# Corner sums in two PSUM banks, and what shares PSUM with them: a deformable convolution with a mixture of experts on one core

## The chip, the core and the metric

The kernel runs on one core of a Trainium2 chip. The metric is the device time of one execution in microseconds (us). The engines are TensorE (PE; its weight loads stand apart as PEld), VectorE (DVE), ScalarE (ACT), GpSimd (POOL) and SyncE (SP). SP and POOL issue the DMAs; the indirect ones, in which a list of row numbers picks the rows in memory, are issued by POOL alone.

## The reference, cut to what matters

Everything is fp32. For a batch of 4 images of 64 x 64 pixels with 256 channels:

```
xn  = layernorm(x)                                     # over channels
off = conv3x3(xn, offset_kernel) + offset_bias         # 27 channels: 9 x (dy, dx), 9 masks
for each pixel and each of 9 taps:
    4 corners of xn around the shifted place, 4 weights w
    bil[tap] = sigmoid(mask) * sum_corner w * xn[corner]
x   = x + concat(bil) @ kernel(9*256 -> 256) + bias
t   = layernorm(x)
top 2 of 8 experts by softmax(t @ router)
x   = x + t + sum over the two: weight * (gelu(t @ w1[e] + b1[e]) @ w2[e] + b2[e])
```

## The kernel before

The 16384 pixels are 128 tiles of 128 pixels; four tiles are a super-tile (32 of them). Each engine runs its own program in which the work stands by slot number; engines meet through semaphores only. A slot is one tap of two tiles, so a super-tile has 18 slots, the gathers fill slots 0 to 575, and what follows them ends at slot 643. The order within a slot is the order of the code.

Ahead of slot 0 and up to slot 123 a first stage runs in steps (`stage_one`, four parts of a step to four slots): it normalizes a block, writes it to the corner tables in memory, and computes the offsets. The offset convolution is cut into row products on PE: for each tile three rows of the 3 x 3 window times two halves of the channels, 81 columns each (three horizontal shifts of 27), all in PSUM bank 5, line 871.

The corner sums run in every slot s:

- POOL issues two gathers (L436), one for each tile, each of 128 rows of 4 KB (the four corners of a pixel), into a ring of ten buffers, that is five slots. It waits until DVE has done slot s-5.
- ACT scales the first corner of each gathered buffer into `bil` in SBUF (L530), a ring of six slots.
- DVE adds the other three corners, six SCALAR_TENSOR_TENSOR of 256 columns (L823): gathered corner times a weight per partition, plus the running sum in `bil`, back into `bil`.
- PE transposes the four 128 x 128 pieces of slot s-1 into PSUM bank 2 or 3 (L981), ACT copies slot s-3 to SBUF as `bt` (L535), and PE multiplies slot s-3 by the convolution weights (`conv`, L897), adding up in banks 0 and 1. In one slot of PE, `conv(s-3)` stands ahead of the transposes of slot s-1.

From slot 96 on sorting and experts lie between: rows are scattered to their expert's place by POOL (L453), and each expert tile of 256 rows, one in 3.55 slots, goes in steps counted from its slot T: transposes at T (L971, bank 4), copy at T+1 (L556), first layer at T+2 (L953, bank 5), gelu at T+3 (L550), second layer at T+4 (L938 and L941, bank 6), copy `y` at T+5 (L539). POOL then fetches the results back (L467), and DVE adds them (L788). A group of four super-tiles is sorted at a time, so 72 slots hold 144 gathers, 32 scatters and 32 fetches. A table of numbers (`schedule`) gives each tile its slot.

An fp32 product of the code is two MATMUL rows in the trace.

## Time and profile before

| what | value |
|---|---|
| runs of the kernel before | 2658.32, 2654.53 and 2642.55 us, median 2654.53 us |
| the profiled execution | 2656.85 us, span of its instructions 2655.0 us |
| mean granted TensorE clock | 0.974 |
| busy share of the span | PE 90%, PEld 80%, DVE 72%, ACT 59%, POOL 71% |
| memory traffic | 869.62 MB by DMA, mean 328 GB/s |

The busy shares are means over stages that have different limits, so they are read stage by stage. POOL's share leaves out the 0.30 us that pass between two DMA issues; the views of waits call that time "issue".

### The profile page before, as it was taken

The page shows a single profiled execution, that of the slowest core. Times are in us where ns is not written, and L with a number is a line of the kernel's source. Part 1 is how long each engine was busy: PE and PEld are TensorE (multiplying, and loading weights), DVE is VectorE, ACT ScalarE, POOL GpSimd, SP SyncE. Part 2 cuts the span into 40 slices and gives each one's busy share as a digit, 9 for nine tenths or more (in the row PEclk, how much of TensorE's full clock was granted, in tenths as well). Part 3 has the DMA queues.
Part 4 walks back from the last instruction along what each step waited for, and adds up shares of the span by engine and source line. Part 5 has one row for each costly group of instructions (what it writes and reads, how often), then busy time and mean ns, then how long its engine had stood idle before and what let it go on. Part 6 is the DMA issues. An engine that isn't in the chain of part 4 may idle for free.

```text
span 2655.0 us, 48995 instructions
## 1 busy us (share of the span) xinstructions
PE 2383.2 (90%) x14726; PEld 2132.0 (80%) x14726; DVE 1903.9 (72%) x5488; ACT 1578.7 (59%) x3808; POOL 1873.8 (71%) x1735
## 2 busy tenths in 40 slices
PE   7899999968988998899998998999899988899895
PEld 7789898957977887778877887888778877799795
DVE  3689889867776788668786778678876778577212
ACT  3555555435655665556665666656656665477685
POOL 1555665777667777777777777777777777786545
PEclk9899999989999999999999999999999999999998
DMA  7999999989989999999999999999999998897565
GB/s 250 329 400 404 402 380 363 328 316 345 355 296 317 359 347 323 325 318 363 355 338 329 366 340 332 339 344 347 344 326 339 341 344 317 282 370 272 188 198 173
DMA packets 369424, 869.62 MB, mean 328 GB/s; under 512 B 49160, under 2 KB 178440, under 8 KB 368912
## 3 DMA queue, kind: packets, MB, share of 16 engines
q0 software_dynamic: 190464, 671.20, 70.0%
q1 hardware_dynamic: 177440, 193.70, 21.5%
q8 instruction: 126, 2.06, 0.3%
q10 hardware_dynamic: 1264, 1.59, 0.2%
q14 instruction: 130, 1.06, 0.1%
HBM read 724.43 MB, written 141.90 MB: 326 GB/s over the span
## 4 chain that ended last, share of the span: by engine, by line
POOL 31%; PE 19%; DMA 17%; DVE 15%; issue 12%; ACT 4%; ACTq 1%; SPq 0%; POOLq 0%; DVEq 0%
POOL arena L436 20%; DMA arena<-corner_table,plan_st 11%; DVE arena L823 8%; PE psum L897 7%; POOL usort L453 6%; DMA yg<-ysort,pos 5%; POOL yg L467 4%; PE psum L871 4%; PE psum L953 2%; PE psum L941 2%; PE psum L981 2%; DVE acc L788 1%; ACT tile_buf L550 1%; ACT arena L530 1%; ACTq L566 1%
## 5 line engine op out<-in xcount | busy, mean ns | idle before, releaser
L823 DVE SCALAR_TENSOR_TENSOR arena<-arena,plan_st 128x256 f32<-128x256 f32 x3456 | 1413.9, 479 | 430.3 <-ACT arena L530 426.9
L436 POOL DMA_INDIRECT arena<-corner_table,plan_st x1152 | 1258.7, 1093 | 453.8 <-issue 259.0
L897 PE MATMUL psum<-wc_sb,bt 128*128 128x256 f32 x4608 | 1139.6, 392 | 154.4 <-ACT bt L535 153.6
L897 PEld LDWEIGHTS psum<-wc_sb,bt 128*128 128x128 f32 x4608 | 859.2, 195 | 286.7 <-ACT bt L535 185.7
L530 ACT ACTIVATE arena<-arena,plan_st 128x256 f32<-128x256 f32 x1152 | 561.4, 506 | 671.8 <-DMA arena<-corner_table,plan_st 663.9
L981 PE MATMUL psum<-ident,arena 128*128 128x128 f32 x2304 | 355.3, 278 | 25.4 <-DVE arena L823 25.4
L981 PEld LDWEIGHTS psum<-ident,arena 128*128 128x128 f32 x2304 | 293.8, 144 | 93.1 <-DVE arena L823 34.4
L467 POOL DMA_INDIRECT yg<-ysort,pos x256 | 267.2, 1044 | 131.9 <-issue 72.4
L535 ACT ACTIVATE bt<-psum 128x512 f32<-128x512 f32 x576 | 334.6, 581 | 13.7 <-PE psum L981 12.8
L453 POOL DMA_INDIRECT usort<-arena,pos x256 | 274.6, 1073 | 92.9 <-issue 77.6
L941 PE MATMUL psum<-experts,tile_buf 128*128 x1312 | 331.6, 381 | 0.0
L953 PE MATMUL psum<-tile_buf,wcur 128*128 128x128 f32 x2624 | 320.9, 276 | 0.0
L953 PEld LDWEIGHTS psum<-tile_buf,wcur 128*128 128x128 f32 x2624 | 308.9, 192 | 2.5 <-issue 0.2
L788 DVE SCALAR_TENSOR_TENSOR acc<-yg,tw,acc 128x256 f32<-128x256 f32 x256 | 124.0, 485 | 216.1 <-ACT acc L573 121.4
L941 PEld LDWEIGHTS psum<-experts,tile_buf 128*128 128x128 f32 x1312 | 227.7, 192 | 22.2
L550 ACT ACTIVATE tile_buf<-psum,experts 128x128 f32<-128x128 f32 x656 | 187.8, 379 | 63.3 <-PE psum L953 63.2
L568 ACT ACTIVATE wcur<-experts 128x512 f32 x328 | 189.4, 629 | 52.5 <-issue 51.8
L871 PE MATMUL psum<-tile_buf,experts 128*128 128x81 f32 x1536 | 193.6, 286 | 1.4 <-ACT tile_buf L497 1.4
L871 PEld LDWEIGHTS psum<-tile_buf,experts 128*128 128x128 f32 x1536 | 190.2, 204 | 2.5 <-issue 2.3
L938 PE MATMUL psum<-biases,picked 128*128 128x256 f32 x328 | 139.1, 424 | 11.0 <-ACT tile_buf L550 10.8
L539 ACT ACTIVATE tile_buf<-psum 128x512 f32<-128x512 f32 x164 | 96.4, 588 | 29.1 <-PE psum L941 28.7
L971 PE MATMUL psum<-ident,xin 128*128 128x128 f32 x656 | 99.1, 274 | 5.2 <-issue 3.4
(102 smaller groups left out, 1441.7 us busy)
## 6 DMA issues: line engine op xcount, KB each, us to landing
xin<-usort SPq DMA_DIRECT2D x164, 256.0 KB, 6.6
ysort<-tile_buf SPq DMA_DIRECT2D x164, 256.0 KB
arena<-in_x SPq DMA_DIRECT2D x64, 512.0 KB, 9.7
corner_table<-arena SPq DMA_DIRECT2D x128, 256.0 KB, 7.4
arena<-corner_table,plan_st POOLq DMA_INDIRECT x1152, 6.9
out<-acc SPq DMA_DIRECT2D x128, 128.0 KB, 5.1
usort<-xin SPq DMA_DIRECT2D x40, 256.0 KB
experts<-in_wblk SPq DMA_DIRECT2D x1, 4108.0 KB, 15.7
```

What stands on the lines that cost most here:

```text
L436: pool.indirect_dma_start(ring[r], None, tables[s // BLOCKS], bass.IndirectOffsetOnAxis(ap=plan_st[:, v // HU, CORNERS, v % HU:v % HU + 1] ...
L453: pool.indirect_dma_start(usort[SORT_IN[gi]], bass.IndirectOffsetOnAxis(ap=pos[:, gi % NG, col + kk:col + kk + 1], axis=0), u[s % UR][:, t ...
L467: pool.indirect_dma_start(yg[:, n % NYG, kk, :], None, ysort[gi % NG], bass.IndirectOffsetOnAxis(ap=pos[:, gi % NG, col + kk:col + kk + 1] ...
L530: act.activation(bil[slot % BILS][:, t, :], ring[r][:, 0:C], ACT.Copy, scale=plan_st[:, v // HU, 0, v % HU:v % HU + 1]).then_inc(first_cor ...
L535: act.activation(bt[:, q % 2, :], psum[:, 2 + q % 2, :], ACT.Copy).then_inc(bt_done, 1)
L550: act.activation(hid[:, i % 2, n:n + ROWS].rearrange("p (q a) -> p a q", a=2), psum[:, bank(i, 5), n:n + ROWS].rearrange("p (a q) -> p a q ...
L823: dve.scalar_tensor_tensor(out=dst, in0=ring[(2 * slot + t) % RING][:, q * C:(q + 1) * C], scalar=plan_st[:, v // HU, q, v % HU:v % HU + 1 ...
L871: ins = pe.matmul(psum[:, 5, x * NV:(x + 1) * NV], uta[:, k, (2 * t + dy) * W:(2 * t + dy) * W + P], woff_sb[:, k, dy, :], start=dy == 0 a ...
L897: ins = pe.matmul(psum[:, h, t * C:(t + 1) * C], bt[:, q % 2, n:n + P], wc_sb[:, w:w + C], start=False, stop=k9 == TAPS - 1 and k == KC - ...
L941: ins = pe.matmul(dst, hid[:, i % 2, n:n + P], experts[:, bass.ds(first + W2_AT + k * C, C)], start=False, stop=k == KC - 1, skip_group_ch ...
L953: ins = pe.matmul(psum[:, bank(i, 5), n:n + ROWS].rearrange("p (a q) -> p a q", a=2), wcur[:, i % NW, h, k * C + m * P:k * C + (m + 1) * P ...
L981: ins = pe.transpose(psum[:, 2 + q % 2, n:n + P], bil[q % BILS][:, t, k * P:(k + 1) * P], ident[:])
```

## The change

From slot 129 on, when the first stage has left PSUM, the running sum of a slot lies in PSUM bank 3 (odd slots) or 6 (even slots): ACT writes the scaled first corner there, DVE adds corners one and two in place, and the third addition writes the finished sum to `bil` in SBUF. ACT's first corner of slot s now also waits until DVE has done slot s-2. To have two banks free, from slot 126 on all transposes go through bank 2 (so those of slot s-1 wait until ACT has copied slot s-2), and an expert tile's second layer goes to the bank of its first, bank 5 (so the next tile's first layer waits until `y` has been copied). ACT's copy to `bt` stands one slot earlier (`COPY_LAG = 2`), while `conv` stays where it was. The copy of `y` stands at T+4, behind the slot's other work. On PE the first layer moves behind the slot's `conv` and transposes. The row products of two neighbouring tiles that read the same rows become one product with 162 columns. Groups 1 to 6 start their tiles at least three slots after the last tile of the group before, which moves the last 44 tiles by two slots; the last slot is 645.

```diff
-LOAD, X_TURN, X_COPY, L1, PICK, GELU, L2, Y_COPY = -3, 0, 1, 2, 2, 3, 4, 5
+LOAD, X_TURN, X_COPY, L1, PICK, GELU, L2, Y_COPY = -3, 0, 1, 2, 2, 3, 4, 4
+COPY_LAG = 2
...
-        x = max(x + 1, scatter_slot[-1] + 4)
+        x = max(x + (3 if g < len(GROUPS) - 2 else 1), scatter_slot[-1] + 4)
...
 def bank(i, n):
-    return n if i < FIRST_LATE or i % 2 == 0 else {4: 2, 5: 3, 6: 0}[n]
+    if i < FIRST_LATE:
+        return {4: 4, 5: 5, 6: 5}[n]
+    return n if i % 2 == 0 else {4: 2, 5: 3, 6: 0}[n]
+IN_BANKS = PARTS * (BATCH * A_STEPS + OFFS_ADD + 1 - A_FIRST) + LAG + 2
+def turn_bank(q):
+    return 2 if q >= IN_BANKS - LAG else 2 + q % 2
+def sum_bank(q):
+    return 3 if q % 2 else 6
...
# ScalarE
+                            if slot == IN_BANKS:
+                                act.wait_ge(a_offev, BATCH * A_STEPS)
+                            if slot >= IN_BANKS + 2:
+                                act.wait_ge(stt, 6 * (slot - 1))
...
-                        act.activation(bil[slot % BILS][:, t, :], ring[r][:, 0:C], ACT.Copy,
+                        dst = psum[:, sum_bank(slot), t * C:(t + 1) * C] if slot >= IN_BANKS else bil[slot % BILS][:, t, :]
+                        act.activation(dst, ring[r][:, 0:C], ACT.Copy,
...
-                if 0 <= (q := slot - LAG) < SLOTS:
+                if 0 <= (q := slot - COPY_LAG) < SLOTS:
                     act.wait_ge(tr, q + 1)
                     at(act, conv_done, q - 1)
-                    act.activation(bt[:, q % 2, :], psum[:, 2 + q % 2, :], ACT.Copy).then_inc(bt_done, 1)
+                    act.activation(bt[:, q % 2, :], psum[:, turn_bank(q), :], ACT.Copy).then_inc(bt_done, 1)
...
# VectorE
-                            dst = bil[slot % BILS][:, t, :]
+                            sum_ = dst = bil[slot % BILS][:, t, :]
+                            if slot >= IN_BANKS:
+                                sum_ = psum[:, sum_bank(slot), t * C:(t + 1) * C]
+                                dst = sum_ if q < CORNERS - 1 else dst
                             dve.scalar_tensor_tensor(out=dst, in0=ring[(2 * slot + t) % RING][:, q * C:(q + 1) * C],
-                                                     scalar=plan_st[:, v // HU, q, v % HU:v % HU + 1], in1=dst,
+                                                     scalar=plan_st[:, v // HU, q, v % HU:v % HU + 1], in1=sum_,
...
# TensorE, row products
-                    for x, t in mine[0:2] if part == 1 else mine[2:]:
-                        for dy in range(3):
+                    for x in range(2) if part == 1 else range(2, many + 1):
+                        if x <= many:
+                            lo, hi = max(x - 1, 0), min(x + 1, many)
                             for k in range(KC):
...
+                        if x < many:
+                            for k in range(KC):
...
# TensorE, transposes of a slot, and the first layer, which moves behind them
-                    at(pe, bt_done, q - 1)
+                    at(pe, bt_done, q if q >= IN_BANKS - LAG else q - 1)
...
+                    if i <= FIRST_LATE:
+                        at(pe, y_done, i)
```

Three places show how the engines' programs move. The first is PE in a slot that has the first layer of an expert tile (slot T+2 of the eleventh tile): `L981`/`L1001` are the transposes, `L897`/`L929` is `conv`, `L953`/`L1014` the first layer. Before:

```order
L953 MATMUL psum<-tile_buf,wcur 128x128 [waits gelu,w1_done,x_copied]
L953 MATMUL psum<-tile_buf,wcur 128x128 x7
L897 MATMUL psum<-wc_sb,bt 128x256 [waits bt_done]
L897 MATMUL psum<-wc_sb,bt 128x256 x3
L981 MATMUL psum<-ident,arena 128x128 [waits bt_done,stt]
L981 MATMUL psum<-ident,arena 128x128 x3
```

Now:

```order
L929 MATMUL psum<-wc_sb,bt 128x256 [waits bt_done]
L929 MATMUL psum<-wc_sb,bt 128x256 x3
L1001 MATMUL psum<-ident,arena 128x128 [waits bt_done,stt]
L1001 MATMUL psum<-ident,arena 128x128 x3
L1014 MATMUL psum<-tile_buf,wcur 128x128 [waits gelu,y_done,w1_done,x_copied]
L1014 MATMUL psum<-tile_buf,wcur 128x128 x7
```

The first layer went from the front of the slot to its end, and waits for one more semaphore, `y_done`.

The second place is ACT in the slot T+4 of the tenth tile and the start of the next slot: `L530`/`L552` are the first corners, `L535`/`L557` the copy to `bt`, `L568`/`L586` the weights of the next tile (`wcur`), `L539`/`L596` the copy of `y`. Before:

```order
L568 ACTIVATE wcur<-experts 128x512
L530 ACTIVATE arena<-arena,plan_st 128x256 [waits g_ready0,tr]
L530 ACTIVATE arena<-arena,plan_st 128x256 [waits g_ready1]
L535 ACTIVATE bt<-psum 128x512 [waits conv_done,tr]
L539 ACTIVATE tile_buf<-psum 128x512 [waits y_out0,l2]
```

Now:

```order
L586 ACTIVATE wcur<-experts 128x512
L596 ACTIVATE tile_buf<-psum 128x512 [waits y_out0,l2]
L552 ACTIVATE psum<-arena,plan_st 128x256 [waits g_ready0,stt,tr]
L552 ACTIVATE psum<-arena,plan_st 128x256 [waits g_ready1]
L557 ACTIVATE bt<-psum 128x512 [waits conv_done,tr]
```

The copy of `y` moved ahead of the next slot's first corners, which now write PSUM and wait for DVE (`stt`) as well as for the gather (`g_ready`).

The third place is PE in the first stage, the third step: `L871` before, `L898` and `L903` now, are the row products; `L848`/`L873` are transposes and `L856`/`L881` the shift products. Before:

```order
L871 MATMUL psum<-tile_buf,experts 128x81 [waits a_vcopy,a_ut]
L871 MATMUL psum<-tile_buf,experts 128x81 x11
L848 MATMUL psum<-ident,arena 128x128 [waits a_ut,a_xn]
L848 MATMUL psum<-ident,arena 128x128 x3
L856 MATMUL psum<-tile_buf,ident 128x81 [waits a_vcopy]
L856 MATMUL psum<-tile_buf 128x81 x2
L871 MATMUL psum<-tile_buf,experts 128x81 x12
```

Now:

```order
L898 MATMUL psum<-tile_buf,experts 128x81 [waits a_vcopy,a_ut]
L898 MATMUL psum<-tile_buf,experts 128x81
L903 MATMUL psum<-tile_buf,experts 128x81 x2
L898 MATMUL psum<-tile_buf,experts 128x162 x2
L903 MATMUL psum<-tile_buf,experts 128x81 x2
L873 MATMUL psum<-ident,arena 128x128 [waits a_ut,a_xn]
L873 MATMUL psum<-ident,arena 128x128 x3
L881 MATMUL psum<-tile_buf,ident 128x81 [waits a_vcopy]
L881 MATMUL psum<-tile_buf 128x81 x2
L898 MATMUL psum<-tile_buf,experts 128x162 x2
L903 MATMUL psum<-tile_buf,experts 128x81 x2
```

A step of four tiles had 24 products of 81 columns; it now has 12 of 81 columns and 6 of 162.

## Rows read from the trace of the kernel before

**Rows 1.** The page, its first part: busy time, share and count of each engine.
```profile
span 2655.0 us, 48995 instructions
...
PE 2383.2 (90%) x14726; PEld 2132.0 (80%) x14726; DVE 1903.9 (72%) x5488; ACT 1578.7 (59%) x3808; POOL 1873.8 (71%) x1735
```

**Rows 2.** Windows: stretch, its length, busy time by engine, granted clock, DMA share, GB/s.
```profile
0.00:87.00 87.00, 68.08 (x458) 66.19 (x459) 29.69 (x131) 33.07 (x62) 10.98 (x18) 1.00 0.77 238
150.00:420.00 270.00, 261.51 (x1819) 243.06 (x1819) 236.60 (x745) 144.37 (x317) 169.85 (x156) 0.99 1.04 397
616.00:780.00 164.00, 154.58 (x939) 138.43 (x938) 130.03 (x366) 104.57 (x252) 112.61 (x96) 0.99 0.92 332
780.00:2340.00 1560.00, 1406.75 (x8301) 1237.07 (x8300) 1169.20 (x3252) 960.00 (x2330) 1217.88 (x1129) 0.98 0.95 337
2447.00:2655.00 208.00, 168.00 (x1146) 153.22 (x1144) 50.99 (x137) 144.42 (x406) 107.78 (x111) 0.94 0.61 187
```

**Rows 3.** Groups by line on POOL, 780 to 2340 us: busy, mean ns, idle before.
```profile
L436 POOL DMA_INDIRECT arena<-corner_table,plan_st x760 | 817.9, 1076 | 229.3 <-issue 174.8 <-DVE arena L823 54.5
L453 POOL DMA_INDIRECT usort<-arena,pos x188 | 205.4, 1093 | 57.3 <-issue 57.3
L467 POOL DMA_INDIRECT yg<-ysort,pos x160 | 173.7, 1086 | 48.8 <-issue 43.0 <-DVE acc L788 5.8
```

**Rows 4.** The same groups on POOL, 2460 to 2640 us.
```profile
L467 POOL DMA_INDIRECT yg<-ysort,pos x63 | 61.0, 968 | 62.4 <-DVE acc L788 31.6 <-issue 21.5 <-DMA ysort<-tile_buf 9.3
L453 POOL DMA_INDIRECT usort<-arena,pos x32 | 31.4, 981 | 24.7 <-PE psum L971 15.3 <-issue 9.4
```

**Rows 5.** Timeline, DVE and POOL at two places: start, length, instruction.
```profile
1403.68 0.88 DVE L823 SCALAR_TENSOR_TENSOR arena<-arena,plan_st 128x256 f32<-128x256 f32 x2
...
1404.11 1.25 POOL L436 DMA_INDIRECT arena<-corner_table,plan_st  x1 [0.30 <-DVE arena L823]
...
671.10 0.68 DVE L699 TENSOR_TENSOR arena<-psum,arena 128x512 f32<-128x512 f32 x1
...
671.45 0.94 POOL L436 DMA_INDIRECT arena<-corner_table,plan_st  x1 [1.90 <-DVE arena L823]
```

**Rows 6.** Timeline of POOL: the first and the last long issue between 780 and 2340 us.
```profile
844.19 2.47 POOL L436 DMA_INDIRECT arena<-corner_table,plan_st  x1 [0.30 <-issue]
...
2333.35 8.40 POOL L436 DMA_INDIRECT arena<-corner_table,plan_st  x1 [0.30 <-issue]
```

**Rows 7.** Waits between 780 and 2340 us: who waited for whom, total, times, longest.
```profile
ACT arena L530 <- DMA arena<-corner_table,plan_st: 530.5, 454, 4.4
...
PE psum L897 <- ACT bt L535: 121.0, 91, 4.1
```

**Rows 8.** Groups by line and form, whole span: prices on DVE and PE.
```profile
L823 DVE SCALAR_TENSOR_TENSOR arena<-arena,plan_st 128x256 f32<-128x256 f32 x3456 | 1413.9, 479 | 430.3 <-ACT arena L530 426.9
...
L897 PE MATMUL psum<-wc_sb,bt 128*128 128x256 f32 x4608 | 1139.6, 392 | 154.4 <-ACT bt L535 153.6
...
L953 PE MATMUL psum<-tile_buf,wcur 128*128 128x128 f32 x2624 | 320.9, 276 | 0.0
...
L774 DVE TENSOR_TENSOR scan<-scan,hot 128x256 f32<-128x256 f32 x7 | 3.0, 425 | 0.2
...
L772 DVE TENSOR_TENSOR scan<-psum,base_ 128x256 f32<-128x256 f32 x7 | 2.9, 416 | 0.0
```

**Rows 9.** Groups by line on PE, 0 to 87 us and then 87 to 540 us.
```profile
L871 PE MATMUL psum<-tile_buf,experts 128*128 128x81 f32 x352 | 53.5, 321 | 1.4 <-ACT tile_buf L497 1.4
...
L871 PE MATMUL psum<-tile_buf,experts 128*128 128x81 f32 x1186 | 140.5, 275 | 0.0
```

**Rows 10.** Waits between 616 and 780 us.
```profile
PE psum L897 <- ACT bt L535: 9.3, 6, 3.5
```

**Rows 11.** Timeline: the six sums of a slot on DVE, two first corners on ACT.
```profile
1402.09 2.46 DVE L823 SCALAR_TENSOR_TENSOR arena<-arena,plan_st 128x256 f32<-128x256 f32 x6 [1.91 <-ACT arena L530]
...
1404.48 0.92 ACT L530 ACTIVATE arena<-arena,plan_st 128x256 f32<-128x256 f32 x2
```

More of the change, by code:

```diff
@@ L527, in _ @@
                             at(act, tr, slot - BILS + 1)
+                            if slot == IN_BANKS:
+                                act.wait_ge(a_offev, BATCH * A_STEPS)
+                            if slot >= IN_BANKS + 2:
+                                act.wait_ge(stt, 6 * (slot - 1))
                         use, r = divmod(2 * slot + t, RING)
                         act.wait_ge(g_ready[r], 16 * use + 16)
-                        act.activation(bil[slot % BILS][:, t, :], ring[r][:, 0:C], ACT.Copy,
+                        dst = psum[:, sum_bank(slot), t * C:(t + 1) * C] if slot >= IN_BANKS else bil[slot % BILS][:, t, :]
+                        act.activation(dst, ring[r][:, 0:C], ACT.Copy,
                                        scale=plan_st[:, v // HU, 0, v % HU:v % HU + 1]).then_inc(first_corner, 1)
-                if 0 <= (q := slot - LAG) < SLOTS:
+                if 0 <= (q := slot - COPY_LAG) < SLOTS:
                     act.wait_ge(tr, q + 1)
                     at(act, conv_done, q - 1)
-                    act.activation(bt[:, q % 2, :], psum[:, 2 + q % 2, :], ACT.Copy).then_inc(bt_done, 1)
-                if (i := TILE_AT.get(slot - Y_COPY)) is not None:
-                    act.wait_ge(l2, i + 1)
-                    at(act, y_out[i % 2], 16 * (i // 2))
-                    act.activation(y[:, i % 2, :], psum[:, bank(i, 6), :], ACT.Copy).then_inc(y_done, 1)
+                    act.activation(bt[:, q % 2, :], psum[:, turn_bank(q), :], ACT.Copy).then_inc(bt_done, 1)
                 if (i := TILE_AT.get(slot - PICK)) is not None:
@@ L574, in _ @@
                                    scale=std1[:, s % KEPT, t:t + 1]).then_inc(acc_set, 1)
+                if (i := TILE_AT.get(slot - Y_COPY)) is not None:
+                    act.wait_ge(l2, i + 1)
+                    at(act, y_out[i % 2], 16 * (i // 2))
+                    act.activation(y[:, i % 2, :], psum[:, bank(i, 6), :], ACT.Copy).then_inc(y_done, 1)
                 for k in range(KC):
@@ L867, in stage_one @@
                         at(pe, a_vcopy, m)
-                    for x, t in mine[0:2] if part == 1 else mine[2:]:
-                        for dy in range(3):
+                    for x in range(2) if part == 1 else range(2, many + 1):
+                        if x <= many:
+                            lo, hi = max(x - 1, 0), min(x + 1, many)
                             for k in range(KC):
-                                ins = pe.matmul(psum[:, 5, x * NV:(x + 1) * NV], uta[:, k, (2 * t + dy) * W:(2 * t + dy) * W + P], woff_sb[:, k, dy, :],
-                                                start=dy == 0 and k == 0, stop=dy == 2 and k == KC - 1)
-                    if part == (3 if len(mine) > 2 else 1):
+                                ins = pe.matmul(psum[:, 5, lo * NV:hi * NV], uta[:, k, 2 * (t0 + x) * W:2 * (t0 + x) * W + P],
+                                                woff_sb[:, k, 2 if x == 0 else 1:2 if x == many else 3, :].rearrange("p d m -> p (d m)"),
+                                                start=x == 0 and k == 0, stop=x == many and k == KC - 1, skip_group_check=True)
+                        if x < many:
+                            for k in range(KC):
+                                pe.matmul(psum[:, 5, x * NV:(x + 1) * NV], uta[:, k, (2 * (t0 + x) + 1) * W:(2 * (t0 + x) + 1) * W + P], woff_sb[:, k, 0, :],
+                                          start=False, stop=False, skip_group_check=True)
+                    if part == (3 if many > 2 else 1):
                         ins.then_inc(a_vert, 1)
@@ L943, in _ @@
                     ins.then_inc(l2, 1)
-                if (i := TILE_AT.get(slot - L1)) is not None:
-                    pe.wait_ge(x_copied, i + 1)
-                    pe.wait_ge(w1_done, 2 * (i + 1))
-                    at(pe, gelu, 2 * KC * (same_banks_before(i) + 1))
-                    for h in range(2):
-                        for m in range(KC):
-                            n = m * TILE + h * ROWS
-                            for k in range(KC):
-                                rows = xt[:, i % 2, k * TILE:(k + 1) * TILE].rearrange("p (a h q) -> p h a q", a=2, h=2)[:, h]
-                                ins = pe.matmul(psum[:, bank(i, 5), n:n + ROWS].rearrange("p (a q) -> p a q", a=2),
-                                                wcur[:, i % NW, h, k * C + m * P:k * C + (m + 1) * P], rows, start=k == 0, stop=k == KC - 1)
-                    ins.then_inc(l1, 1)
                 if (i := TILE_AT.get(slot - X_TURN)) is not None:
@@ L980, in _ @@
                             n = k * 2 * P + t * P
-                            ins = pe.transpose(psum[:, 2 + q % 2, n:n + P], bil[q % BILS][:, t, k * P:(k + 1) * P], ident[:])
+                            ins = pe.transpose(psum[:, turn_bank(q), n:n + P], bil[q % BILS][:, t, k * P:(k + 1) * P], ident[:])
                     ins.then_inc(tr, 1)
+                if (i := TILE_AT.get(slot - L1)) is not None:
+                    pe.wait_ge(x_copied, i + 1)
+                    pe.wait_ge(w1_done, 2 * (i + 1))
+                    at(pe, gelu, 2 * KC * (same_banks_before(i) + 1))
+                    if i <= FIRST_LATE:
+                        at(pe, y_done, i)
+                    for h in range(2):
+                        for m in range(KC):
+                            n = m * TILE + h * ROWS
+                            for k in range(KC):
+                                rows = xt[:, i % 2, k * TILE:(k + 1) * TILE].rearrange("p (a h q) -> p h a q", a=2, h=2)[:, h]
+                                ins = pe.matmul(psum[:, bank(i, 5), n:n + ROWS].rearrange("p (a q) -> p a q", a=2),
+                                                wcur[:, i % NW, h, k * C + m * P:k * C + (m + 1) * P], rows, start=k == 0, stop=k == KC - 1)
+                    ins.then_inc(l1, 1)
                 i, part = a_step_at(slot)
```

4 lines of the change are left out of this document (2 added, 2 removed).

## The prediction

> **What bounds the kernel now.** I read the busy shares first [rows 1]: PE has 90%, and no engine is full. A mean over stages hides the bound, so the next view is the windows by stage [rows 2]. In the first 87 us PE is busy for 68.08 us, twice as long as any other engine. From 150 to 420 us PE has 97% and the DMA engines move 397 GB/s at a share of 1.04, the highest of any stage: two limits at once. From 780 to 2340 us, 59% of the time, no engine reaches 91%, and DMA carries only 337 GB/s.
>
> That long stage is POOL's. Its 1108 indirect DMAs are busy 1197 us, and the idle time in front of them, 335 us, is no more than 0.30 us before each one [rows 3]. With POOL's other 21 us [rows 2, 3] that makes 1553 of 1560 us: POOL issues without a pause. The waits say the same from the other end: ACT stands 530.5 us for gathers to land, and PE 121.0 us for the copies that ACT makes behind them [rows 7]. The stage has 760 gathers, so 380 slots of 4.11 us; a slot holds 3.70 us of PE, 3.08 of DVE and 2.53 of ACT [rows 2].
>
> What sets POOL's pace? One of these DMAs takes 1.080 us in that stage [rows 3], but 0.973 us near the end, where DVE adds no corners [rows 4]. The timeline shows why: a gather that starts 0.45 us before the second of two sums ends takes 1.25 us, while one that starts under an addition with one input in PSUM, 0.33 us before it ends, takes 0.94 [rows 5]. POOL is held until a DVE instruction with two inputs in SBUF is over. The corner sums are such instructions, and the change takes one of the two inputs out of SBUF.
>
> **The change, part by part.** The sum is made against the profiled execution, 2656.85 us, which stands 2.3 us above the median of the runs.
>
> *Sums in PSUM.* Upper end: all 1108 DMAs fall from 1.080 to 0.973 us, 119 us. Part of that excess is something else: 28 of them, from 2.47 us at 844 to 8.40 us at 2333 [rows 6], take 74.7 us together, 47 more than 28 short ones, and no single sum of 0.48 us [rows 8] holds POOL for 2 us. That leaves 72 us. Lower end: 0, if the weight that DVE reads from SBUF holds POOL as well. Rows 5 are nearest to the changed instruction, so I go near the upper end, less what PE takes back: 1560 - 72 = 1488 us would be 3.92 us a slot, PE fills 94% of it, and in the 12 of every 72 slots that have neither scatter nor fetch PE, not POOL, is the slower one (2 x 1.38 = 2.8 us of POOL against 3.70). I take five sixths: **60 us**.
>
> Does a sum itself get longer? No row writes PSUM from DVE. An addition of 256 columns that reads PSUM takes 416 ns, one that reads SBUF alone 425 [rows 8]; I take no difference. Both directions are covered anyway: DVE's 3.08 us lie in a slot of 3.9. The Trainium skill speaks against it ("VectorE: DVE Perf Modes", the section on the TRN2 errata): an instruction with a PSUM source pays 120 cycles where an SBUF source pays 58, an estimate of 0.065 us for each sum or 0.39 us a slot. By it DVE would have 3.47 us in a slot and the sum would stay; the two rows disagree with it.
>
> *One bank for transposes, `bt` copied a slot earlier.* Before, the transposes of slot s-1 and `conv(s-3)` both needed copy s-3, which stands behind the first corners of slot s. Now `conv(s-3)` needs what ACT did a slot earlier, and only the transposes behind it need the copy that stands after the first corners of slot s. PE's wait in front of `conv` should go. Between 780 and 2340 us this is no gain of its own, since POOL is the bound; from 616 to 780 us, where PE has 94%, it is at most 9.3 us [rows 10], at least 0: **5 us**. ACT queues the first corners and with them DVE behind this copy.
>
> *Row products.* A step of four tiles goes from 48 MATMULs of 81 columns to 24, and 12 of 162. The price of 162 columns lies between 0.122 us (128) and 0.247 (256) [rows 8]: 0.156. In the gather stage one of 81 costs 140.5 / 1186 = 0.118 us [rows 9], so a step falls from 5.69 to 4.70 us; 21 such steps and three of three tiles (0.64 us each) give 22 us. But DMA is at 397 GB/s there, and beyond 420 us DVE is close; 0 to 22, I take **5 us**. In the first 87 us one costs 53.5 / 352 = 0.152 us, and seven steps and a short one would give 13.5 us; PE is the fullest engine there; 0 to 13.5, I take **10 us**.
>
> *Second layer in bank 5, `y` copied at T+4, tiles two slots later.* The next tile's first layer stands at T+5 or T+6 of its predecessor, behind a `conv` that waits for the same slot of ACT as the copy of `y`: covered; without that cover PE loses up to a copy of 0.58 us a tile. Behind that copy on ACT stand the next first corners; on SP the wait for it moves a slot ahead too, so the loads queued there come no later. One more tile falls behind slot 575: PE's 168 us there [rows 2] for 36 tiles make 5 us, taken from the stage before: **0**, within 5 either way.
>
> Sum: 60 + 5 + 5 + 10 = 80 us; 2656.85 - 80 = 2577, and 2.3 less for the median: **2575 us**. With the steps' own bounds this case reaches from 2545 to 2615.
>
> **The rivals.**
>
> *PE keeps its waits.* If the 121 us of PE's waits [rows 7], 0.32 us a slot, only move from `conv` to the transposes, a slot can't fall below 3.70 + 0.32 = 4.02: 0.085 us less in each of the 447 slots from 129 on, 38 us; with the row products 15: 2602. For it: the transposes still wait for a copy behind the first corners. Against: two microseconds of `conv` now stand ahead of that wait.
>
> *No relief.* DVE still reads the gathered corner and the weight from SBUF. If either holds POOL, 1.080 us stays, and only 20 us remain: 2635. The change would not do what it says. Against: the second place in rows 5, though that instruction has no such weight.
>
> *The ring of two becomes the bound.* ACT could be up to three slots ahead of DVE; now it waits for DVE's slot s-2. If ACT comes late to the first corners, held by `y` or the transposes, DVE stands still for a slot's sums, 2.46 us [rows 11]. DVE has 4.11 - 3.08 = 1.03 us free a slot, 3.6 us for each tile's 3.55 slots, so this decides beyond one and a half slots of sums lost per tile. At two it costs 4.92 - 3.64 = 1.28 us for each of 120 tiles, 154 us, and the relief is worth nothing: 2657 + 154 - 20 - 2 = 2789. Against: ACT is the least busy engine, and the pair of first corners takes 0.92 us [rows 11] within the 2.46 that the slot before gives. By the errata rule above DVE's free time would be 0.64 us a slot, and one slot of sums per tile would decide.
>
> **How the numbers follow.** The forecast has 0.58, PE's waits 0.17, no relief 0.14, the ring of two 0.11. One per cent, 26 us, is about what a measurement here can tell from no change. Below 2628 lie the first two, but for 0.02: faster 0.73; no relief and that 0.02: same 0.16; slower 0.11. Every part at its upper bound (72, 9, 22 and 13.5 us) gives 2538; the range starts at 2535 and leaves 0.05 below it, for long DMAs that shrink too. It ends at 2645, beyond no relief, so that the ring of two and little else, 0.13, lies above.
>
> **What would show it.** Right: between 780 and 2340 us the mean of POOL's gathers falls to about 0.98 us, a slot to about 3.95 us, PE's share there rises past 92%, the wait of `conv` for `bt` nearly goes, DVE's sums stay near 480 ns, and PE's row products fall by about 30 us. Wrong: gathers that stay at 1.08 us (no relief); transposes that wait for `bt` some 0.3 us a slot (PE's waits); DVE's idle time before the sums put down to ACT where no gather is late (the ring of two).

## The result and the profile after

Four runs of the changed kernel have a median of 2550.72 us (2542.65 to 2554.00), four of the kernel before on the same chip 2648.54: a ratio of **0.961, 95% interval 0.958 to 0.964**. The forecast was 2575 us within 2535 to 2645. The profiled execution took 2552.25 us, with a span of 2550.4, against 2655.0 in the span of before: 104.6 us less.

The busy shares and the costliest groups of the page of after (line, engine, operation, count; busy time, mean ns of one; idle time ahead of them). `L823` is now `L848`, `L436` `L453`, `L530` `L552`, `L535` `L557`, `L897` `L929`:

```profile
PE 2316.8 (91%) x14358; PEld 2067.1 (81%) x14358; DVE 1885.0 (74%) x5488; ACT 1576.1 (62%) x3808; POOL 1711.1 (67%) x1735
...
L929 PE MATMUL psum<-wc_sb,bt 128*128 128x256 f32 x4608 | 1109.0, 384 | 28.4 <-ACT bt L557 28.3
L848 DVE SCALAR_TENSOR_TENSOR psum<-arena,plan_st,psum 128x256 f32<-128x256 f32 x1788 | 742.3, 483 | 305.0 <-ACT psum L552 302.9
...
L557 ACT ACTIVATE bt<-psum 128x512 f32<-128x512 f32 x576 | 338.6, 588 | 185.2 <-PE psum L1001 183.3
...
L848 DVE SCALAR_TENSOR_TENSOR arena<-arena,plan_st,psum 128x256 f32<-128x256 f32 x894 | 386.7, 473 | 0.0
L848 DVE SCALAR_TENSOR_TENSOR arena<-arena,plan_st 128x256 f32<-128x256 f32 x774 | 316.8, 477 | 88.3 <-ACT arena L552 87.8
```

POOL lost 163 us of busy time with the same 1735 instructions [rows 1]; DVE lost only 19: a sum takes about the same wherever its running value lies, 483 ns from PSUM to PSUM, 473 from PSUM to SBUF, 477 in SBUF. `conv`'s idle time for `bt` fell from 154.4 us [rows 8] to 28.4.

The windows of after (columns as in [rows 2]), the head, the gather stage, and the long stage:

```profile
0.00:80.00 80.00, 50.09 (x390) 47.76 (x390) 31.34 (x136) 35.05 (x66) 19.49 (x27) 0.94 0.93 303
80.00:400.00 320.00, 299.65 (x1945) 273.44 (x1945) 280.66 (x884) 178.80 (x377) 193.45 (x182) 0.97 1.04 396
...
755.00:2250.00 1495.00, 1406.85 (x8545) 1251.91 (x8543) 1181.72 (x3336) 971.50 (x2384) 1115.93 (x1154) 0.99 0.98 361
```

POOL's groups by line in the long stage, to be held against [rows 3]:

```profile
L453 POOL DMA_INDIRECT arena<-corner_table,plan_st x785 | 751.7, 958 | 262.6 <-issue 166.4 <-DVE arena L848 51.8 <-DVE psum L848 44.1
L470 POOL DMA_INDIRECT usort<-arena,pos x188 | 187.4, 997 | 57.3 <-issue 57.3
L484 POOL DMA_INDIRECT yg<-ysort,pos x160 | 155.8, 974 | 48.8 <-issue 47.9 <-DMA plan_st<-plans 0.6 <-DVE acc L810 0.3
```

A gather takes 0.958 us where it took 1.076. The stage has 785 gathers, so 392.5 slots of 3.81 us (4.11 before). POOL is still nearly full: its 1133 DMAs are busy 1095 us, the usual pauses of 0.30 us in front of them make 340, and its other work 21, together 1456 of the 1495 us. Of the 96 us in front of gathers that end with DVE, only 26 us, in 23 places, go beyond such a pause. PE has 94%, and DMA carries 361 GB/s where it carried 337.

Where the 104.6 us came from, by the starts of gathers and of the last slot's `conv` in the two traces:

| stretch | before, us | after, us | gained |
|---|---|---|---|
| start to the first gather | 86.7 | 68.5 | 18.2 |
| first gather to slot 129's | 529.2 | 531.4 | -2.2 |
| slot 129's gather to slot 558's | 1738.8 | 1624.3 | 114.5 |
| slot 558's gather to `conv` of slot 575 | 100.4 | 106.7 | -6.3 |
| from there to the end | 199.9 | 219.5 | -19.6 |

So the long stage gave more than forecast, the head more too, and the end took 26 us back that the forecast did not have.

### The profile page after: what moved, and what is told of

It is laid out like the page before. It is cut to its first block, busy times and chain, and to the rows that moved or that the text cites. A ratio compares the mean times of both kernels' runs of the same rounds, so it can differ in the third digit from the quotient of the medians.

```text
span 2550.4 us, 48440 instructions
## 1 busy us (share of the span) xinstructions
PE 2316.8 (91%) x14358; PEld 2067.1 (81%) x14358; DVE 1885.0 (74%) x5488; ACT 1576.1 (62%) x3808; POOL 1711.1 (67%) x1735
## 3 DMA queue, kind: packets, MB, share of 16 engines
q14 instruction: 130, 1.06, 0.1%
## 4 chain that ended last, share of the span: by engine, by line
PE 28%; DMA 23%; DVE 17%; POOL 14%; issue 9%; ACT 7%; ACTq 2%; SPq 1%; POOLq 0%; DVEq 0%
DMA arena<-corner_table,plan_st 14%; PE psum L929 11%; POOL arena L453 10%; DVE arena L848 5%; DMA xin<-usort 5%; PE psum L1014 5%; PE psum L973 5%; DVE psum L848 4%; PE psum L1001 3%; POOL usort L470 3%; ACT tile_buf L568 2%; DMA yg<-ysort,pos 2%; ACTq L584 1%; POOL yg L484 1%; PE psum L991 1%
## 5 line engine op out<-in xcount | busy, mean ns | idle before, releaser
L453 POOL DMA_INDIRECT arena<-corner_table,plan_st x1152 | 1134.2, 985 | 503.9 <-issue 244.8
L929 PE MATMUL psum<-wc_sb,bt 128*128 128x256 f32 x4608 | 1109.0, 384 | 28.4 <-ACT bt L557 28.3
L848 DVE SCALAR_TENSOR_TENSOR psum<-arena,plan_st,psum 128x256 f32<-128x256 f32 x1788 | 742.3, 483 | 305.0 <-ACT psum L552 302.9
L929 PEld LDWEIGHTS psum<-wc_sb,bt 128*128 128x128 f32 x4608 | 848.9, 192 | 128.9 <-ACT bt L557 30.5
L552 ACT ACTIVATE psum<-arena,plan_st 128x256 f32<-128x256 f32 x894 | 401.4, 475 | 244.5 <-DMA arena<-corner_table,plan_st 207.3
L557 ACT ACTIVATE bt<-psum 128x512 f32<-128x512 f32 x576 | 338.6, 588 | 185.2 <-PE psum L1001 183.3
L1001 PE MATMUL psum<-ident,arena 128*128 128x128 f32 x2304 | 354.4, 277 | 86.1 <-DVE arena L848 42.1
L1001 PEld LDWEIGHTS psum<-ident,arena 128*128 128x128 f32 x2304 | 284.0, 143 | 170.3 <-DVE arena L848 65.2
L848 DVE SCALAR_TENSOR_TENSOR arena<-arena,plan_st,psum 128x256 f32<-128x256 f32 x894 | 386.7, 473 | 0.0
L848 DVE SCALAR_TENSOR_TENSOR arena<-arena,plan_st 128x256 f32<-128x256 f32 x774 | 316.8, 477 | 88.3 <-ACT arena L552 87.8
L484 POOL DMA_INDIRECT yg<-ysort,pos x256 | 248.9, 972 | 148.8 <-issue 79.3
L1014 PE MATMUL psum<-tile_buf,wcur 128*128 128x128 f32 x2624 | 325.3, 278 | 2.8 <-ACT tile_buf L596 2.8
L470 POOL DMA_INDIRECT usort<-arena,pos x256 | 258.4, 1010 | 99.9 <-issue 77.6
L1014 PEld LDWEIGHTS psum<-tile_buf,wcur 128*128 128x128 f32 x2624 | 311.7, 195 | 4.3 <-issue 4.0
L568 ACT ACTIVATE tile_buf<-psum,experts 128x128 f32<-128x128 f32 x656 | 188.1, 377 | 124.3 <-PE psum L1014 124.1
L552 ACT ACTIVATE arena<-arena,plan_st 128x256 f32<-128x256 f32 x258 | 127.0, 505 | 193.4 <-DMA arena<-corner_table,plan_st 190.0
L586 ACT ACTIVATE wcur<-experts 128x512 f32 x328 | 189.0, 625 | 80.6 <-issue 79.9
```

What stands on the lines that cost most here:

```text
L453: pool.indirect_dma_start(ring[r], None, tables[s // BLOCKS], bass.IndirectOffsetOnAxis(ap=plan_st[:, v // HU, CORNERS, v % HU:v % HU + 1] ...
L470: pool.indirect_dma_start(usort[SORT_IN[gi]], bass.IndirectOffsetOnAxis(ap=pos[:, gi % NG, col + kk:col + kk + 1], axis=0), u[s % UR][:, t ...
L484: pool.indirect_dma_start(yg[:, n % NYG, kk, :], None, ysort[gi % NG], bass.IndirectOffsetOnAxis(ap=pos[:, gi % NG, col + kk:col + kk + 1] ...
L552: act.activation(dst, ring[r][:, 0:C], ACT.Copy, scale=plan_st[:, v // HU, 0, v % HU:v % HU + 1]).then_inc(first_corner, 1)
L557: act.activation(bt[:, q % 2, :], psum[:, turn_bank(q), :], ACT.Copy).then_inc(bt_done, 1)
L568: act.activation(hid[:, i % 2, n:n + ROWS].rearrange("p (q a) -> p a q", a=2), psum[:, bank(i, 5), n:n + ROWS].rearrange("p (a q) -> p a q ...
```

## The experiments

Ratios are to runs of the kernel before on the same chip in the same session. The theory after the result: POOL's hold under DVE's sums, all of it, was the long stage's bound; the row products pay only in the head; moving `bt`, the first layer and the tiles gains nothing and costs the end. The rival: the long POOL issues are something else, as the prediction had it, and the gain above 60 us comes from the new order on PE and ACT.

**Row products alone (before + the paired products).**

```diff
-                    for x, t in mine[0:2] if part == 1 else mine[2:]:
-                        for dy in range(3):
+                    for x in range(2) if part == 1 else range(2, many + 1):
+                        if x <= many:
+                            lo, hi = max(x - 1, 0), min(x + 1, many)
...
```

> The kernel before with the paired row products alone. In the changed kernel the first gather starts 18.2 us earlier and the last sum of slot 126 still stands 16 us earlier. If the row products made that, this kernel has the first gather at 68 to 70 us, PE's row products fall from 194 us to about 160, everything behind moves up by some 16 us without getting shorter, and the ratio to the kernel before is 0.994, about 15 us less. If the head's gain came from the earlier copy or the moved first layer, the first gather stays at 87 us and the ratio at 1.000.

Measured: 2632.0 us, ratio 0.992 (0.991 to 0.994), so 20 us. First gather at 69.0 us; slot 129's at 594.6, 21.3 us earlier than in before, so the head gives 17.7 and the gather stage 3.6. POOL's DMAs from slot 129 to 558 keep a mean of 1.082 us. The row products' share of the change lies nearly all in the first 70 us.

**The copy to `bt` a slot earlier, alone.**

```diff
-                if 0 <= (q := slot - LAG) < SLOTS:
+                if 0 <= (q := slot - 2) < SLOTS:
```

> The kernel before with the copy to bt one slot earlier alone (two transpose banks, sums in SBUF). If POOL's held issues bound the stage after slot 129, PE's 121 us of waiting between 780 and 2340 us go down and the time hardly moves: 0 to 10 us less, ratio 0.996 to 1.000, gathers stay at 1.08 us. If PE's waits on the copy were the bound, the ratio is 0.98 or lower.

Measured: 2667.3 us, ratio 1.006 (1.004 to 1.008): some 15 us slower by the medians, a miss for every theory. The row on `conv` in this run:

```profile
L897 PE MATMUL psum<-wc_sb,bt 128*128 128x256 f32 x4608 | 1116.6, 386 | 28.4 <-ACT bt L535 28.1
```

The wait went exactly as in the changed kernel, from 154.4 to 28.4 us, and bought nothing: from slot 129 to 558 the stage took 1737.4 us against 1738.8. From slot 558's gather to the last `conv` this run took 112.2 us against 100.4, and its first gather came at 92.6 us, though nothing of the edit lies there; the clock, below, accounts for that.

**The changed kernel with its sums back in SBUF.** All the rest stays: one bank for transposes, the earlier copy, the moved first layer, the later tiles, the paired products.

```diff
-                        dst = psum[:, sum_bank(slot), t * C:(t + 1) * C] if slot >= IN_BANKS else bil[slot % BILS][:, t, :]
+                        dst = bil[slot % BILS][:, t, :]
...
-                            if slot >= IN_BANKS:
-                                sum_ = psum[:, sum_bank(slot), t * C:(t + 1) * C]
-                                dst = sum_ if q < CORNERS - 1 else dst
```

> The changed kernel with the running sums back in SBUF (ACT and DVE write bil from slot 129 on as before); every wait, bank and order of the change stays. If the second SBUF input of the sums holds POOL, gathers go back from 0.96 to about 1.08 us, issues longer than 1.4 us come back (28 and more, none in the changed kernel), the stretch from slot 129 to 558 gets some 95 to 110 us longer and the ratio to the kernel before is 1.00 (0.99 to 1.01: row products give 15 us, the tail takes 18). If the order of conv, copy and first layer made the gain, the time stays near 2551 us, ratio 0.96.

Measured: 2653.0 us, ratio 1.001 (0.999 to 1.003). POOL's gathers in the long stage:

```profile
L453 POOL DMA_INDIRECT arena<-corner_table,plan_st x754 | 804.4, 1067 | 230.8 <-issue 174.1 <-DVE arena L845 56.6
```

Slot 129 to 558 takes 1732.1 us. Against the changed kernel's 1624.3, **the place of the sums is worth 108 us by itself**, and the rest of the change nothing in that stage: the first run (same paired products, old order) takes 1732.2 us there. Against that run's 2632.0 us the rest of the change costs 21 us, and it lies at the end: from slot 558's gather on this run takes 324 us, the changed kernel 326, the first run 304, before 300.

**Half of the sums in PSUM** (the slot's second tile; the first stays in SBUF).

```diff
-                            if slot >= IN_BANKS:
+                            if slot >= IN_BANKS and t == 1:
```

> The changed kernel with the sum of the first tile of each slot in SBUF and that of the second in PSUM, so that instructions with two SBUF inputs alternate with ones that have one. If the issues longer than 1.4 us come from POOL being held through an unbroken run of instructions with two SBUF inputs, they vanish here as they did in the changed kernel, since no two such instructions follow each other; only the short holds remain at about half their sum: 35 to 45 us, gathers near 1.01 us, ratio 0.972 to 0.98. If the long ones have another cause that follows the volume of SBUF traffic (descriptors, landing transfers), about half of them stay, and the ratio is 0.98 to 0.985.

Measured: 2594.3 us, ratio 0.979 (0.976 to 0.981). The run tells the long issues apart. Of the 1210 indirect DMAs that start between the gathers of slots 129 and 558, counted in each trace against 0.966 us, the mean in after:

| kernel | mean, us | over 1.4 us | their excess, us | 1.05 to 1.4 us | their excess, us |
|---|---|---|---|---|---|
| before | 1.087 | 35 | 64 | 360 | 83 |
| changed, sums in SBUF | 1.073 | 33 | 48 | 347 | 81 |
| changed, half in PSUM | 1.012 | 0 | 0 | 268 | 56 |
| changed | 0.966 | 0 | 0 | 36 | 7 |

With half of the sums in SBUF, each sum with two SBUF inputs is followed by one that reads PSUM, and the long issues are gone altogether, while two thirds of the short ones' excess stays. The timeline of before shows what they were. DVE and POOL at 2080 us, and at 2331 us, where the second POOL issue is that of 8.40 us in [rows 6]:

```profile
2079.49 7.21 DVE L823 SCALAR_TENSOR_TENSOR arena<-arena,plan_st 128x256 f32<-128x256 f32 x18
...
2081.06 1.01 POOL L436 DMA_INDIRECT arena<-corner_table,plan_st  x1 [0.19 <-issue]
2082.38 1.19 POOL L436 DMA_INDIRECT arena<-corner_table,plan_st  x1 [0.30 <-issue]
2083.87 3.65 POOL L436 DMA_INDIRECT arena<-corner_table,plan_st  x1 [0.30 <-DVE arena L823]
...
2331.36 9.57 DVE L823 SCALAR_TENSOR_TENSOR arena<-arena,plan_st 128x256 f32<-128x256 f32 x24
...
2331.83 1.21 POOL L436 DMA_INDIRECT arena<-corner_table,plan_st  x1 [0.30 <-DVE arena L823]
```

DVE does 18 sums without a gap, until 2086.70. Two DMAs begin and end under them; the third, begun at 2083.87, ends at 2087.52, 0.82 us after the last sum. The 24 sums end at 2340.93. One DMA passes under them in 1.21 us; the next, begun at 2333.35, ends at 2341.75, again 0.82 later. **So POOL mostly slips in between two sums, but in the long issues it waits out all that is left of their run.** Of the 1210 DMAs of before, 452 begin under no corner sum and take 0.968 us on the mean; 758 begin under one and take 1.158. Of these 758, 410 end while the run still goes on, each within 1.30 us; the 35 long ones all end behind it, 0.81 to 1.27 us after its last sum. What lets one DMA through and holds the next is not shown. Of the 35, 25 begin within 0.03 us of the start of a sum, but so do 70 of those that pass.

In after, DVE and then POOL under 18 sums without a gap (six of them carry the third corner):

```profile
890.95 1.66 DVE L848 SCALAR_TENSOR_TENSOR psum<-arena,plan_st,psum 128x256 f32<-128x256 f32 x4
892.52 0.86 DVE L848 SCALAR_TENSOR_TENSOR arena<-arena,plan_st,psum 128x256 f32<-128x256 f32 x2
...
891.42 0.93 POOL L453 DMA_INDIRECT arena<-corner_table,plan_st  x1 [0.31 <-issue]
892.66 0.95 POOL L484 DMA_INDIRECT yg<-ysort,pos  x1 [0.30 <-issue]
893.92 0.95 POOL L484 DMA_INDIRECT yg<-ysort,pos  x1 [0.30 <-issue]
```

These DMAs start under sums that read PSUM, the first fetch (`yg`) under sums that also write SBUF, and take 0.93 to 0.95 us. The weight per partition, which these sums still read from SBUF, does not hold POOL here: the rival of no relief is out. The Trainium skill ("SBUF — State Buffer", section "Who interferes with whom") says that a DVE instruction with two SBUF inputs contends with a GpSimd instruction that reads SBUF, and that one with at most one SBUF input, outside the modes that use both ports, does not. This case's traces agree, with 1.087 us for a DMA in before against 0.966 in after.

**The changed kernel again.** No edit.

> The changed kernel itself, run beside the next ones so that they can be compared: 0.961 of the kernel before, within 0.003.

Measured: 2551.7 us, ratio 0.958 (0.956 to 0.960).

**The first layer of the late tiles back ahead of the transposes.** Behind the last gathers a slot of PE is little more than one expert tile, with no `conv` to stand between its parts.

```diff
+                if (i := TILE_AT.get(slot - L1)) is not None and i > FIRST_LATE:
+                    pe.wait_ge(x_copied, i + 1)
...
                 if (i := TILE_AT.get(slot - X_TURN)) is not None:
...
-                if (i := TILE_AT.get(slot - L1)) is not None:
+                if (i := TILE_AT.get(slot - L1)) is not None and i <= FIRST_LATE:
```

> The changed kernel, with the first layer of the late tiles (those after the gathers) ahead of the next tile's transposes again. Theory: the tail loses because the first layer stands behind those transposes; the period of a late tile falls from about 4.85 to 4.55 us, 26 tiles, some 8 us less than the changed kernel, ratio 0.958. Rival: the later copy of y or the scatters set that period; then no change, 0.961.

Measured: 2541.2 us, ratio 0.955 (0.953 to 0.957), and again in a later session:

> The changed kernel with the first layer of late tiles ahead of the transposes, again, for comparison with the run before it: 0.955 to 0.958 of the kernel before.

2541.8 us, ratio 0.958 (0.957 to 0.960). It is 10 us faster than the changed kernel, five runs of each beside one another: 2538.8 to 2546.9 against 2545.6 to 2554.9. Windows of the same 50 us, first of the changed kernel:

```profile
2450.00:2500.00 50.00, 46.94 (x314) 40.63 (x313) 10.66 (x22) 39.70 (x118) 18.10 (x19) 1.00 0.60 180
```

then of this one:

```profile
2450.00:2500.00 50.00, 47.84 (x333) 43.97 (x333) 10.53 (x23) 41.92 (x122) 21.31 (x22) 1.00 0.66 195
```

A late tile has 30 MATMULs, so 314 are 10.5 tiles of 4.8 us each and 333 are 11.1 of 4.5. From the last `conv` to the end this kernel takes 211.3 us, the changed one 219.5, before 199.9: 8 of the 19.6 us are the order of first layer and transposes. This is the best of the kernels here.

**The same, with a group's tiles two slots after the last ones, not three.**

```diff
-        x = max(x + (3 if g < len(GROUPS) - 2 else 1), scatter_slot[-1] + 4)
+        x = max(x + (2 if g < len(GROUPS) - 2 else 1), scatter_slot[-1] + 4)
```

> The same, and a group's tiles start two slots after the last tile of the group before instead of three. Theory: the last 44 tiles come one slot earlier, so another 3 to 4 us less than with the first layer alone: 11 us below the changed kernel, ratio 0.957. Rival: a first layer that waits for the copy of y one slot sooner costs as much at the group borders: same as the run before.

Measured: 2548.0 us, ratio 0.957 (0.955 to 0.959): not faster than the run without it but 7 us slower, a miss. In its trace the late tiles come 3 us earlier up to tile 130 and lose 10 us between tiles 130 and 132. There the last group's routing (`L943`, `L949`) now shares its slots with a first layer, and PE stands behind ACT. The waits and the windows of that place:

```profile
PE psum L949 <- ACT ut L601: 3.1, 1, 3.1
...
PE psum L943 <- ACT ut L601: 2.3, 1, 2.3
```

```profile
2357.00:2364.00 7.00, 6.04 (x30) 5.19 (x30) 0.00 (x0) 0.91 (x4) 5.47 (x6) 0.76 0.43 137
2364.00:2371.00 7.00, 3.92 (x22) 3.67 (x21) 0.00 (x0) 3.27 (x8) 5.17 (x6) 0.75 0.41 147
2371.00:2374.00 3.00, 3.00 (x10) 2.55 (x11) 2.34 (x20) 0.00 (x0) 2.39 (x3) 0.50 0.32 116
```

Behind these stops the granted clock is 0.76, 0.75 and 0.50 in the three windows (0.50 is the lower level, 1.2 GHz), and the 17 us hold 62 MATMULs; the run before has 103 in the 17 us around its routing, at 1.00. So two stops of 2 to 3 us, with the lower clock behind them, go with a loss of some 10. One slot earlier is worth about 3 us, as expected, but not where it lays the routing across a tile.

**A ring of one** (ACT's first corners of slot s wait for DVE's slot s-1).

```diff
-                                act.wait_ge(stt, 6 * (slot - 1))
+                                act.wait_ge(stt, 6 * slot)
```

> The changed kernel, but ACT's first corners of slot s wait for DVE's slot s-1, not s-2: a ring of one. It prices the rival in which the ring becomes the bound. If the ring of two stood close to it, DVE now idles for ACT in every slot: 0.46 us of first corner and 2.46 us of sums in a row, with DVE's other work some 3.9 to 4.2 us instead of 3.8, so 40 to 170 us more in 430 slots, 2590 to 2720 us. If the ring is far from a bound, one is nearly as good as two: within 10 us of the changed kernel.

Measured: 2577.0 us, ratio 0.968 (0.966 to 0.970), 25 us above the changed kernel: between the two expectations. From slot 129 to 558 it takes 1649.3 us, 25.0 more, 0.06 us a slot. The waits of the long stage show where:

```profile
ACT psum L552 <- DVE arena L848: 133.7, 83, 3.0
```

In the changed kernel's long stage the same wait has 11.0 us in 9 times. Even half the ring would have left most of the gain; the rival of the ring, at 2789 us, was far off.

**TensorE's clock in the head.** Why did pairing products give 17.7 us, when all of them in the head cost PE 53.5 us [rows 9]? The timeline of PE in before, ahead of and behind 50 us:

```profile
45.76 2.55 PE L871 MATMUL psum<-tile_buf,experts 128*128 128x81 f32 x11
48.10 1.06 PE L848 MATMUL psum<-ident,arena 128*128 128x128 f32 x4
...
58.02 2.82 PE L871 MATMUL psum<-tile_buf,experts 128*128 128x81 f32 x24
60.67 0.60 PE L848 MATMUL psum<-ident,arena 128*128 128x128 f32 x4
```

and in after:

```profile
21.00 1.06 PE L903 MATMUL psum<-tile_buf,experts 128*128 128x81 f32 x4
...
23.01 0.58 PE L903 MATMUL psum<-tile_buf,experts 128*128 128x81 f32 x4
```

Eleven products of 81 columns start in 2.34 us at 45 us, 0.213 each; 24 start in 2.65 us at 58 us, 0.110 each. Four transposes take 1.06 us and then 0.60. In before the distance halves at 51.2 us, in after at 23.0. Windows of the same 10 us, before and then after:

```profile
30.00:40.00 10.00, 10.00 (x50) 10.00 (x49) 2.07 (x11) 3.15 (x6) 0.66 (x1) 1.00 1.00 353
```

```profile
30.00:40.00 10.00, 9.63 (x81) 9.21 (x80) 3.34 (x20) 5.76 (x12) 2.01 (x2) 1.00 1.00 354
```

PE was all but full in both, with 50 MATMULs in the one and 81 in the other. The granted clock of 1.00 in the row of before is no reading: the trace has the clock on record only from 51.4 us on (in after from 23.0), and a stretch without a record is shown as 1.00, in the first row of [rows 2] too. Both records begin at the full clock, just where the distance halves; a run below has both levels on record and shows that the long distance is the lower clock. By the trace of before the work of 28 us at the long distance takes 14 at the short one, so by this estimate 14 of the 17.7 us are the clock, and about 4 the products saved. A second case of it is the run with `bt` alone: there the distance halves at 63.3 us, where its record of the clock begins too, 12.1 later than in before, and the first gather comes 5.9 us later, half of that. That the halving comes earlier with paired products is seen in all eleven profiles that have them (23.0 to 26.5 us) and in none of the three without (50.6 to 63.3); why, no run shows. Three runs tried to bring it about otherwise, with products on zeros while PE has nothing to do:

```diff
+            pe.wait_ge(s_warm, 1)
+            for _ in range(WARM):                      # 12
+                pe.matmul(psum[:, 1, 0:C], bt[:, 0, 0:P], bt[:, 0, 0:C], start=True, stop=True)
             pe.wait_ge(s_ident, 16)
```

> The kernel before, with 12 products of 256 columns on zeros that TensorE does in its first 15 us, in which it would stand idle; their results are never used. In the profile of before TensorE's MATMULs come 0.213 us apart until 50 us and 0.112 from then on; with paired row products the change comes at 22 to 24 us. Theory: the first gather comes 18 us earlier because TensorE reaches the short distance earlier, not because there are fewer products. Then these products alone do it: first gather near 70 us, ratio 0.993. Rival: the pairing itself saves the time; then the first gather stays at 86 to 92 us and the ratio at 1.000.

Measured: 2651.6 us, ratio 1.000 (0.999 to 1.002). PE in its first 25 us:

```profile
1.08 8.01 PE L841 MATMUL psum<-bt 128*128 128x256 f32 x24 [1.08 <-POOL bt L409]
15.44 1.09 PE L854 MATMUL psum<-ident,arena 128*128 128x128 f32 x4 [6.35 <-ACT arena L506]
...
20.63 5.25 PE L877 MATMUL psum<-tile_buf,experts 128*128 128x81 f32 x24
```

The added products themselves sped up, from 0.427 us apart at 4 us to 0.216 at 6 us, but were over at 9.1 us. Behind a stop of 6.35 us PE was at the long distance again and stayed there until 50.6 us; the first gather came at 87.0. Here the clock is on record from 6.3 us on, and two windows of 10 us on either side of 50.6 settle what the distance is:

```profile
20.00:30.00 10.00, 10.00 (x49) 9.93 (x49) 2.85 (x18) 3.53 (x7) 2.14 (x3) 0.50 1.01 310
...
55.00:65.00 10.00, 9.81 (x89) 9.60 (x89) 0.34 (x2) 5.40 (x11) 0.00 (x0) 1.00 0.61 164
```

At a granted clock of 0.50, which is 1.2 GHz, PE is full with 49 MATMULs; at 1.00, 2.4 GHz, it does 89. So the run did not hold the condition that it was to test, and whether the higher clock alone would give the 14 us is argued from the two cases above, not shown by an edit. The same products ahead of the paired ones:

> The kernel before with the row products paired and with the same 12 products ahead. Against the run before it gives the price of pairing by itself. Theory: the first gather moves from about 70 to 64 to 67 us (8 us at the long distance become 4, and a few fewer products), ratio 0.990 to 0.991. Rival: 0.992, as with the pairing alone.

2631.0 us, ratio 0.9925 (0.991 to 0.994), the same as pairing alone; and ahead of the best kernel:

> The changed kernel with the first layer of late tiles ahead of the transposes, and the same 12 products ahead: 3 to 5 us less than without them, ratio 0.001 to 0.002 below that of the next run. Rival: the stage behind is bound by DMA and takes it back: no difference.

2541.6 us, ratio 0.958 (0.957 to 0.960), the same as without them beside it (2541.8). Both expectations of a gain missed, behind stops of 6.79 and 6.99 us at the same place.

## Why the forecast held, and which of its steps did not

**Sums in PSUM, 60 us: the mechanism was right, the size was not; the runs show 108.** The step that failed is the sentence that the 28 long issues are "something else", because no single sum of 0.48 us can hold POOL for 2 us. That took 47 us off the 119. One sum can't, but the rest of a run of sums can, and [rows 6] should have been read beside DVE's row at the same time, 24 sums from 2331.36 to 2340.93. In the changed kernel no DMA between the gathers of slots 129 and 558 takes over 1.4 us. The factor of five sixths held: 1210 DMAs at 0.966 us where the sums in SBUF give 1.073 are 129 us less of POOL, and 108 of them came, 0.83. It was a guess all the same. Its 12 slots of 72 without scatter or fetch are 41 by the order of POOL's DMAs in the trace of before, and PE at 94% did not become the bound alone, as POOL is still nearly full. Of the 21 us that did not come, most shows as gathers that wait for DVE: between 755 and 2250 us, and beyond the pauses of 0.30 us, 26 us in after against 3 with the sums in SBUF.

**A sum's own length, no difference: held.** 483 and 473 ns against 477. The rule of the Trainium skill that was weighed there ("VectorE: DVE Perf Modes", the section on the TRN2 errata) would by the estimate made from it have each sum with a PSUM source 0.065 us longer; these rows show at most 0.006. The two additions near it, 416 and 425 ns [rows 8], were the right guide.

**`bt` a slot earlier, 5 us: missed.** The wait in front of `conv` went, as said, and the time did not fall. Alone the edit costs 15 us by the medians; its profile, 12.8 us longer than that of before, has 5.9 more in the head, where the clock rose later, 11.8 more in the last slots with gathers, and 5 less between. What in those slots makes ACT's earlier copy dear stays open, as does whether the later rise of the clock comes of the edit. The estimate took a wait of PE for time of the kernel in a stage where other work was due anyway.

**Row products, 10 + 5 us: 17.7 + 3.6 by the run that has them alone.** The total was near, the split was not. The step that failed is that the head's gain is a count of products times a price. That price, 0.152 us [rows 9], was a mean over two levels of the clock, 0.213 up to 51 us and 0.110 from then on, and the edit moved the border between them, which no count of products can show. The bound of 13.5 us was therefore too low. The check named there, 30 us off PE's row products, failed as put: their groups have 188.4 us now against 194.0. By the starts in the timeline from 100 us on a step of 48 took 5.3 us and takes 4.2 (24 at 0.105 and 12 at 0.144); the groups hide it, since neighbours overlap in them.

**Second layer, `y` and the later tiles, 0 within 5: missed by 20 us.** The cover that was named, `conv` ahead of the first layer, does not exist behind slot 575, where there is no `conv`. There the first layer stood behind the next tile's transposes (8 us, given back when it is moved), and the tiles came two slots late: the copy of `y` of tile 128 stands 3.9 us behind the last `conv` in before and 11.8 in after. That is 8 more; the remaining 4 are not told apart.

**The rivals.** PE keeps its waits: no. Over the whole span the waits of `conv` for `bt` fell from 154.4 us to 28.4, and the transposes wait 3.4 us for it; but their waits for DVE's sums grew from 25.4 us to 82.3:

```profile
PE psum L1001 <- DVE arena L848: 42.1, 37, 11.9
PE psum L1001 <- DVE psum L848: 40.2, 23, 4.5
...
PE psum L1001 <- ACT bt L557: 3.4, 5, 1.2
```

So PE did keep part of its waits, at another place, and a slot takes 3.81 us, below the floor of 4.02 that this rival set. No relief: no. The ring of two: no; a ring of one costs 25 us.

So the profile's gain of 104.6 us stands 25 above the forecast sum of 80, in errors of both signs: 8 too little in the head and 50 in the long stage, against 7 too much in the stage between and 26 at the end. That these partly cancel is luck. The case of 2545 to 2615 that the prediction gives beside its sum does not follow from its terms, which reach 2538 by its own count.

## What to carry to other kernels

Where POOL issues indirect DMAs and is the bound, look at what DVE does at that moment: additions with both inputs in SBUF held it here, mostly for part of one sum and at times for all that was left of an unbroken run, and moving the running sum to PSUM cost DVE nothing. Read a wait that a change removes against the stage's bound before giving it a price, and price a step's tail apart from its steady state, since the work that covers it in the one is absent in the other. A mean over a stretch with two levels of the clock is not a price, and a granted clock of 1.00 ahead of the first record is not a reading.

## What the runs showed of the hardware that was not expected

- Of 758 indirect DMAs that POOL began under back-to-back additions with two SBUF inputs, 410 passed under the run within 1.30 us, while 35 ended 0.81 to 1.27 us after the whole run and took up to 8.40 us instead of 0.95.
- ACT's scaling of 256 columns takes 475 ns into PSUM and 505 into SBUF (`L552`):

```profile
L552 ACT ACTIVATE psum<-arena,plan_st 128x256 f32<-128x256 f32 x894 | 401.4, 475 | 244.5 <-DMA arena<-corner_table,plan_st 207.3
...
L552 ACT ACTIVATE arena<-arena,plan_st 128x256 f32<-128x256 f32 x258 | 127.0, 505 | 193.4 <-DMA arena<-corner_table,plan_st 190.0
```

- PE, busy 10.00 of every 10 us from 20 to 50 us in before with products of 81 columns for the most part, issued at half its later pace all that time; in the run with products on zeros, which has the same stretch on record, PE is as busy and the granted clock is 0.50 throughout. With paired products the clock rose at 23.0 to 26.5 us.
